# 41 more products of ones by ones on TensorE between attention and the experts

### What does this kernel compute?

```python
# x, ctx: 64 sequences of 64 rows, 128 wide (4,096 tokens)
x = x + attention(layernorm(x), ctx, ctx, Wq, Wk, Wv, Wo)   # 16 heads of 64
y = layernorm(x)
xn = y * scale * rsqrt(mean(y ** 2) + 1e-6)
ids = argmin(|xn|^2 + |centroid|^2 - 2 * xn @ centroids.T)   # one of 8 experts per token
for e in range(8):                                          # hidden width 256
    a, g = split(xn @ up_w[e])
    out = where(ids == e, (a * silu(g)) @ down_w[e], out)
x = x + out + y
```

### Which lines change?

Four calls of `stay_awake` are added on TensorE: 3 products before the distances, 7 before the ranks, 5 before the wait for the places, and 26 before the wait for the table of tiles. The 20 products behind that wait stay.

```diff
             stay_awake(24)
             turn_normed(last, last % 2)
+            stay_awake(3)
             dots(last)
+            stay_awake(7)
             ranks(last)
+            stay_awake(5)
             pe.wait_ge(place_done, last + 1)
             pe.wait_ge(dots_taken, last + 1)
 
             mm(S_BANK[1][:, 0:EXPERTS], ones_b[:], seen[:], start=True, stop=True).then_inc(counts_ready, 1)
 
+            stay_awake(26)
             pe.wait_ge(tiles_found, 1)
             pe.wait_ge(up_rest, UP_PIECES)
             stay_awake(20)
```

### What did one profiled run look like?

How to read it: one execution, slowest core, us unless ns; L and a number is a source line. 1 busy time by engine, 2 the same in 40 slices (tenths; PEclk the granted TensorE clock), 3 DMA queues, 4 the chain that set the end, 5 groups by cost and what they waited for, 6 DMA issues and landing times.

```text
span 491.6 us, 12281 instructions
## 1 busy us (share of the span) xinstructions
PE 436.8 (89%) x4299; PEld 313.1 (64%) x4300; DVE 246.0 (50%) x699; ACT 277.6 (56%) x573; POOL 242.5 (49%) x277
## 2 busy tenths in 40 slices
PE   3999999999998999999989999999987727999990
PEld 3846667666665776667657666767666413888870
DVE  2254445364635654654555365636748461554550
ACT  3857656675575667566756665575764121555540
POOL 1532224726454463448245736554375430677773
PEclk9999999999999999999999999999998958999996
DMA  9800100001001101100010001000000033444410
GB/s 253 276 23 24 44 1 23 23 23 46 23 24 48 39 5 43 45 23 23 23 47 23 23 23 45 24 23 33 13 2 24 23 122 90 120 118 116 118 56 0
DMA packets 24689, 25.47 MB, mean 52 GB/s; under 512 B 2707, under 2 KB 20245, under 8 KB 24640
## 3 DMA queue, kind: packets, MB, share of 16 engines
q1 hardware_dynamic: 20160, 17.20, 12.4%
q0 software_dynamic: 2864, 6.50, 3.7%
q10 hardware_dynamic: 1616, 1.06, 0.7%
HBM read 17.19 MB, written 8.08 MB: 51 GB/s over the span
## 4 chain that ended last, share of the span: by engine, by line
PE 78%; ACT 6%; DVE 4%; issue 4%; DMA 3%; POOL 2%; SPq 1%; POOLq 0%; DVEq 0%
PE bank L572 17%; PE bank L587 11%; PE bank L623 11%; PE bank L580 10%; PE bank L613 7%; PE bank L818 7%; PE bank L597 5%; PE bank L802 4%; ACT kp L845 2%; PE bank L636 2%; ACT attended L863 2%; PE bank L809 2%; DMA values<-wq_t 1%; ACT xnT L883 1%; PE bank L567 1%
## 5 line engine op out<-in xcount | busy, mean ns | idle before, releaser
L482 POOL TENSOR_TENSOR soft<-soft,inv 128x1024 f32<-128x1024 f32 x32 | 60.9, 1904 | 123.0 <-DVE inv L1013 123.0
L845 ACT COPY kp<-bank 128x512 f32<-128x512 f32 x128 | 74.5, 591 | 73.4 <-PE bank L572 69.1
L572 PE MATMUL bank<-rounded,parts 128*128 128x512 f32 x384 | 113.7, 419 | 0.0
L1006 DVE TENSOR_REDUCE top<-bank 128x8 f32<-128x512 f32 x64 | 43.9, 685 | 132.2 <-PE bank L587 132.2
L572 PEld LDWEIGHTS bank<-rounded,parts 128*128 128x128 f32 x384 | 65.6, 190 | 33.6 <-issue 22.9
L587 PE MATMUL bank<-kp,xT 128*64 128x512 f32 x256 | 62.0, 605 | 9.6 <-issue 4.8
L623 PE MATMUL bank<-wo_sb,attended 128*128 128x128 f32 x512 | 63.7, 278 | 0.2 <-ACT attended L863 0.2
L623 PEld LDWEIGHTS bank<-wo_sb,attended 128*128 128x128 f32 x512 | 61.0, 195 | 0.7 <-ACT attended L863 0.7
L580 PE MATMUL bank<-rounded 128*128 128x512 f32 x192 | 57.3, 412 | 1.4 <-ACT kp L845 1.1
L858 ACT COPY turned<-bank 128x512 f32<-128x512 f32 x64 | 37.6, 587 | 24.1 <-PE bank L597 24.1
L536 POOL DMA_INDIRECT out<-kp,numbers x40 | 39.9, 998 | 13.1 <-POOL spare_p L297 12.9
(11 more groups left out here) (149 smaller groups left out, 580.3 us busy)
## 6 DMA issues: line engine op xcount, KB each, us to landing
kp<-sorted_rows SPq DMA_DIRECT2D x40, 130.0 KB, 2.1
ctxT<-ctx_t SPq DMA_DIRECT2D x9, 256.0 KB, 2.9
xres<-x SPq DMA_DIRECT2D x8, 256.0 KB, 2.8
xin<-x SPq DMA_DIRECT2D x8, 256.0 KB, 3.4
upw<-up_w SPq DMA_DIRECT2D x1, 2048.0 KB, 11.7
out<-kp,numbers POOLq DMA_INDIRECT x40, 2.4
sorted_rows<-pad_row ACTq DMA_DIRECT2D x4, 130.0 KB, 3.1
sorted_rows<-pad_row SPq DMA_DIRECT2D x4, 130.0 KB, 3.7
```

Of the source, the lines that this page charges most:

```text
L482: nc.gpsimd.tensor_tensor(rows_of, rows_of, inv[:, b2].unsqueeze(2).to_broadcast([P, HEADS, SEQ]), ALU.mult).then_inc(normed, 1)
L572: last = mm(bank[:, :], a[:, h, :], c[:, par], start=(n == 0), stop=(n == 2))
L845: copy(kp[:, par, h, :], bank[:]).then_inc(kp_out, 1)
L1006: seq.then(v.tensor_reduce(top[:, b], bank, AX_X, ALU.max))
```

### How long did it take before?

| what | value |
|---|---|
| time, median of 3 | 496.5 us |
| the profiled execution | 493.32 us, of which the span on the core is 491.6 us |
| TensorE busy | 436.8 us (89% of the span) |
| mean granted TensorE clock | 0.971 |
| granted clock, 392 to 408 us | 0.50 in every stretch of 2 us |
| padding writes in the chain that ended last | 3.87 us, from 403.61 us |
| expert loop | from about 412 us to the end |

### Did it help?

New time over old: 1.0059, so slower.

The changed kernel takes 498.31 us (median of 20 runs) and the kernel before 495.31 us (20 runs). The ratio is 1.0059, with a 95% interval of 1.0043 to 1.0075: slower by 2.9 us (2.1 to 3.7). The profiled execution took 496.87 us, its span 495.1 us.

What follows compares the result with a forecast made beforehand. It took a chain of waits up to the tile load near 411.9 us as the bound, then TensorE in the 20 expert pairs. 496.5 + 0.5 + 1.7 = 498.7 us; it predicted 498.5, range 494.5 to 501.5.

Steps and rivals of the forecast that it cites:

- The clock falls before the distances, and the added products do not hold it: Last group's tail: clock falls at about 391.6 us after a 1.95 us idle; the three products run at 1.2 GHz.
- The distances start 0.5 us later: Ahead of the distances: three added products take 1.2 to 1.3 us in a 0.67 us wait, delaying them about 0.5 us.
- The 7 and the 5 fit their waits once the clock is back: Around the ranks: these added products, like the 26, fit their waits, leaving +0.5 us up to the tile load.
- the first term: Delay from the last group's transposes up to the tile load: +0.5 us.
- The return of the clock: After the fall at the distances: 2.4 GHz returns after about 4.5 us of products, as from 404.1 to roughly 408.6.
- The last 20 now run at 2.4 GHz, end too early, and the first pairs start at 1.2 GHz: Head of the expert loop: products end near 409 us, load near 412.4; slow first pairs cost +1.5 to +2.2 us.
- An idle of over 3 us is longer than the 1.95 us after which the clock fell: Ahead of the expert loop: so long an idle should drop the clock to 1.2 GHz for about 4.5 us.
- The strongest way to the other side: Added products hold the clock, distances take about 0.95 us instead of 1.88, loop starts warm: 495.5 us; no separate chance.
- the second: Loss in the expert loop's first pairs from starting at 1.2 GHz: +1.5 to +2.2 us, summed as 1.7.

### Why the prediction of 498.5 us was right, and where its steps missed

The main cause of the loss is that products put ahead of the distances and the ranks run at 1.2 GHz and outlast the waits they were put into, the seven ahead of the ranks above all, so the counts, and with them the padding, the tile table and the loads, come later. From the start of the last group's transposes to the counts, five profiles of kernels with all 15 early products show 7.97 to 8.29 us. Of four profiles of kernels without them three show 6.72 to 6.78 us and one 5.75. On average that is 1.7 us. With 1, 3 and 3 early products it was 7.01 and 6.90 us. Of the 1.7 us 0.5 us lies ahead of the distances, and the ranks follow the distances by 4.5 us in all five instead of 3.6 in three of the four. The last five early products fit their wait: the counts follow the ranks by 1.69 us instead of 1.66.

The timings agree. With 1, 3 and 3 products in place of 3, 7 and 5, and the other 26 kept, the kernel took 1.0001 of the time before (0.9980 to 1.0021), against 1.0059 for the whole change. With the 26 alone it was 1.0000 (0.9978 to 1.0022), with the 15 early ones alone 1.0032 (1.0011 to 1.0054). So the mere number of added instructions costs nothing that these timings show.

The second cause is the clock at the head of the expert loop. The last 20 products now find it at 2.4 GHz, last 4.5 us instead of 6.7, and end 5.0 us ahead of the first up product instead of 2.7. In four profiles this stretch, with only two transposes in it, was 4.8 to 5.4 us long, and the clock was lost each time; in five it was 2.5 to 3.8 us, and the clock was lost twice. The whole change with the stretch filled with products took 1.0027; the kernel before with the products ahead of the loop cut from 20 to 11, and nothing else, took 1.0026 (1.0002 to 1.0050).

How the loss divides between the two is less certain than that both exist. From the transposes to the counts two profiles of each kernel show 8.0 and 8.2 us against 6.8 and 5.8, on average +1.8 us; from the first up product to the third pair's they show 7.8 and 7.6 against 6.4 and 6.4, +1.3 us; the stretch between is equal within 0.1 us on average, though over ten profiles of eight kernels it moves by 0.7 us. Together that is about 3 us, where two sets of timed runs gave 2.9 and 2.4 us. Two things stay open:

- The kernel with 1, 3 and 3 early products is faster than the whole change by about 2.6 us, and the stretch up to the counts, 7.0 us instead of 8.2, explains 1.2 of them. The rest would have to come from the loop, where its one profile, of the slowest of its 12 timed executions, lost the clock as well.
- Both profiles of the kernel before are of its faster half. Of its 81 executions timed beside the experiments 38 have a mean granted clock of 0.967 or more and take 494.6 us on average, and 43 have 0.966 or less and take 496.3. The two commonest values are 0.971 and 0.964; an estimate from them is 7 us more at 1.2 GHz, about as long as the second fall of the changed kernel lasted (413.2 to 420.1 us). So the kernel before, too, may lose the clock at the loop in half of its executions, or elsewhere: no profile shows where.

Point by point:

- The clock falls before the distances, and the added products do not hold it: right. It fell at about 392.8 us, about 0.5 us after the transposes had begun, behind an idle of 1.96 us. The distances took 1.72 us instead of 1.88, little gain.
- The distances start 0.5 us later: 0.23 us in the first pair of profiles, and 0.5 us on the average of five profiles with the early products against four without. Right.
- The 7 and the 5 fit their waits once the clock is back: wrong for the 7, and the step that mis-sized the first term (0.5 us forecast, 1.2 us in the first pair of profiles, 1.7 us on the average of nine). The return of the clock was taken from the 20 products at the loop, 4.5 us. Here it came about 7.3 us after the transposes began, and 7.1 us in the second profile. With transposes, distances of 8 columns and products mixed it was 7.0 to 7.3 us in all five profiles with the 15 early products; a solid row of products brought it back after 3.3 to 5.3 us in six. So the seven took 2.9 us in a wait of 1.7 us. The Trainium skill, TensorE: Matmul & The Clock Gate, section "Wait — 56ns, not 53.3ns?", gives 426.7 ns from start to start for 512 columns at the lower clock and 215.7 ns at the higher; the trace agrees, 2.94 us for seven is 0.42 us each, and 5.34 us for 24 is 0.22 us.
- The last 20 now run at 2.4 GHz, end too early, and the first pairs start at 1.2 GHz: right, 1.35 and 1.2 us against a forecast of 1.7. In the second profile the clock fell only 0.2 us after the first up product had begun.
- An idle of over 3 us is longer than the 1.95 us after which the clock fell: the outcome was right, the rule was not. With the 26 alone TensorE had 3.8 us with only two transposes in it and kept its clock; with 31 products instead of 20 it had 2.6 us with the same two transposes and lost it.
- The strongest way to the other side was the distances at full clock. It exists, worth 0.8 us for the distances themselves, but without early products: one of four such profiles had them at 1.06 us, and none of the seven with early products did.

That 498.5 us stood so near the measured 498.3 us is in part luck. The sum began at 496.5 us, the median of three runs, where 20 runs give 495.3; it added 2.2 us, to 498.7, where the measured change is 2.9. The two errors offset each other. Within the 2.2 us the first term was too small by over 1 us, and the second too large by about 0.4 us.

### What carries over to other kernels?

Size products that only keep TensorE's clock by the time they take at 1.2 GHz, since they are needed just where the clock may be down: seven of 0.42 us do not fit a wait of 1.7 us, and of the 1.2 us by which they outlast it 0.9 us was lost between the distances and the ranks. Filler that brings the clock back earlier also makes the filler behind it run faster and end sooner, so the last stretch ahead of the work that counts must be sized again, by when its input arrives. Look at more than one profile of a kernel before a gain or loss of a microsecond is put down to the clock, and at where the profiled execution stands among the timed ones: three of the profiles here were of the slowest of their 12 executions.

### What did the runs show of the hardware that was not expected?

- The same kernel loses the clock at different points of its program. In the kernel before it fell about 0.3 us after the last transposes began in one profile and about 3.4 us after in the other, which moved the distances from 1.88 to 1.06 us and the counts by 1.0 us.
- The clock can fall after work has begun again: in the kernel without the 26 it fell about 0.9 us into the first up products, in the one with 31 products instead of 20 ahead of the loop about 0.3 us into them, and in the second profile of the changed kernel about 0.2 us. The length of the gap alone did not decide it: 3.8 us was survived and 2.6 us was not. The Trainium skill, TensorE: Matmul & The Clock Gate, section "What's actually happening", says that the number of products at the lower clock at a kernel's start is "run-variable", since the gate's watch runs freely of the program. Here it is a fall in the middle of the kernel that moves between two profiles of the kernel before, and the time it moves is that 1.0 us.
- A row of 46 products (the 26 and the last 20) that started at 1.2 GHz took 11.98 us in the kernel without early products, and the same row started at 2.4 GHz took 10.41 us (the second profile of the changed kernel). A filler's end moves by more than a microsecond with the clock that it finds.
